# A transformer block on one core: another order of its first and last slots, and its dummy transposes laid out anew

**Trace summary.** The page is one execution under the profiler, slowest core; times in us unless marked ns, Lnnn a source line. Parts: engine busy times, 40 slices in busy tenths (PEclk is TensorE's granted clock), DMA queues, the critical chain, the costliest instruction groups (busy, mean ns, idle before and its releaser), DMA issues. The chain is left out here.

```text
span 1226.8 us, 37232 instructions
## 1 busy us (share of the span) xinstructions
PE 1195.1 (97%) x10428; PEld 913.0 (74%) x10428; DVE 1114.9 (91%) x3722; ACT 990.3 (81%) x2878; POOL 876.1 (71%) x1389
## 2 busy tenths in 40 slices
PE   7899999999999999999999999999999999999877
PEld 5577777777777777777777777777777777777666
DVE  5797999999999999999999999999999999999967
ACT  6888898888888888888888888798888888888621
POOL 2575667778777787777788777777867778777761
PEclk9999999999999999999999999999999999999989
DMA  5576656566555656555565665666656565666630
GB/s 106 138 182 168 174 151 162 152 162 168 152 154 146 169 148 175 151 155 160 142 174 148 164 162 146 154 156 162 167 149 161 140 166 156 156 156 153 160 81 22
DMA packets 132525, 185.58 MB, mean 151 GB/s; under 512 B 40200, under 2 KB 66784, under 8 KB 132320
## 3 DMA queue, kind: packets, MB, share of 16 engines
q1 hardware_dynamic: 82128, 98.99, 31.3%
q10 hardware_dynamic: 50192, 84.21, 26.5%
HBM read 11.10 MB, written 4.19 MB: 12 GB/s over the span
## 5 line engine op out<-in xcount | busy, mean ns | idle before, releaser
L599 POOL TENSOR_SCALAR sc<-sc,rinv 128x128 f32<-128x128 f32 (+3 forms) x1024 | 537.0, 542 | 292.9 <-DVE rinv L1081 289.7
L762 ACT ACTIVATE sc<-sc,negmax 128x384 f32<-128x384 f32 (+3 forms) x1024 | 562.8, 552 | 157.5 <-DVE negmax L1070 114.8
L1070 DVE CUSTOM_DVE_ANT_0 sc<-bank,mask 128x512 f32<-128x512 f32 (+3 forms) x1024 | 436.6, 485 | 71.0 <-issue 53.1
L251 PE MATMUL bank<-k_sb,q_sb 64*128 64x512 f32 (+3 forms) x2048 | 314.7, 444 | 5.5 <-ACT k_sb L783 2.5
L267 PE MATMUL bank<-pT,v 128*64 128x128 f32 x5120 | 309.9, 276 | 8.1 <-DMA pT<-squares 5.3
L267 PEld LDWEIGHTS bank<-pT,v 128*64 128x64 f32 x5120 | 279.0, 137 | 50.6 <-issue 45.8
L251 PEld LDWEIGHTS bank<-k_sb,q_sb 64*128 64x128 f32 x2048 | 167.6, 187 | 142.2 <-issue 100.3
L1091 DVE STREAM_TRANSPOSE squares<-sc 128x1024 f32<-128x1024 f32 (+1 forms) x192 | 194.7, 1042 | 4.7 <-DMA pT<-squares 2.2
L1091 DVE STREAM_TRANSPOSE w_in<-sc 128x1024 f32<-128x1024 f32 (+1 forms) x192 | 192.2, 1039 | 1.8 <-POOL sc L599 1.6
L762 ACT ACTIVATION_READ_ACCUMULATOR sc<-sc,negmax 128x1 f32 x1024 | 193.6, 189 | 0.0
L374 PEld LDWEIGHTS bank<-wo_sb,zT 128*128 128x128 f32 x1024 | 131.2, 192 | 9.8 <-issue 0.7
(11 more groups left out here) (131 smaller groups left out, 1670.9 us busy)
## 6 DMA issues: line engine op xcount, KB each, us to landing
pT<-squares ACTq DMA_DIRECT2D x512, 80.0 KB, 2.3
pT<-squares SPq DMA_DIRECT2D x512, 80.0 KB, 2.4
pT<-w_in SPq DMA_DIRECT2D x512, 80.0 KB, 2.5
pT<-w_in ACTq DMA_DIRECT2D x512, 80.0 KB, 2.5
x_in<-ttn_normalized_resid_pre SPq DMA_DIRECT2D x16, 256.0 KB, 3.6
x<-ttn_normalized_resid_pre SPq DMA_DIRECT2D x16, 256.0 KB, 3.1
out_x<-y_out SPq DMA_DIRECT2D x32, 128.0 KB, 2.5
w_in<-in_L_attn_Ks SPq DMA_DIRECT2D x2, 256.0 KB, 5.0
```

Of the source, the lines that this page charges most:

```text
L251: last = nc.tensor.matmul(to[a][:, at:at + m], q_sb[rows, hs % 2, P * i:P * i + P], k_sb[rows, hs % 2, 0:m], start=True, stop=True)
L599: last = nc.gpsimd.tensor_scalar(p, p, rinv[:, h % 2, a, i:i + 1], 1.0, ALU.mult, ALU.mult)
L762: last = nc.scalar.activation(p, p, ACT.Exp, scale=-1.0, bias=negmax[:, he % 2, a, i:i + 1], accum_out=rsum[:, he % 2, a, i:i + 1])
L1070: last = nc.vector.tensor_tensor_reduce(out=sc[:, h % 2, a, AT[i]:AT[i] + m], in0=bank_at[f"S{c}{a}", h][:, at:at + m], in1=mask[:, SEQ - ...
```

**Timings so far.**

- median of three runs: 1229.36 us (1229.16 to 1230.98)
- the profiled execution: 1228.53 us, of which the trace's span is 1226.8 us
- PE matmul busy: 1195.1 us, 97% of the span
- PE weight load busy: 913.0 us, 74%
- DVE busy: 1114.9 us, 91%
- ACT busy: 990.3 us, 81%
- POOL busy: 876.1 us, 71%

**Reference program.**

```
x = x + attention(layernorm(x))          # 16 heads of 64, causal, softmax, biases on q, k, v and out
x = x + ffn(layernorm(x))
ffn(x) = fp4(silu(fp4(x) Wg') * (fp4(x) Wu')) Wd'      # Wg', Wu', Wd' are the weights through fp4 too
fp4(v): each block of 16 values is scaled by its largest absolute value / 6, rounded to the grid
        0, 0.5, 1, 1.5, 2, 3, 4, 6 with its sign, and scaled back
```

**Modification.** No instruction that computes a result is added or removed, and the loop is untouched. The streams of PE, ACT, DVE, POOL and SP are written in another order ahead of the loop and behind it, and the dummy transposes behind the loop are redistributed: 88 in place of 90.

```
 PE, behind the loop
+            oproj(124)
             values(125)
             xq_turn(28)
             gate_up(28, 0)
             gate_up(28, 1)
             values(126)
-            oproj(124)
+            oproj(125)
+            oproj(126)
+            values(127)
             hq_turn(27)
-            oproj(125)
-            values(127)
-            oproj(126)
             oproj(127)
             xq_turn(29)
             warm_end(4)
             gate_up(29, 0)
             gate_up(29, 1)
-            warm_end(7)
+            down(27)
+            warm_end(14)
             hq_turn(28)
-            down(27)
-            warm_end(7)
+            warm_end(6)
             down(28)
-            warm_end(7)
+            warm_end(3)
...
-            warm_end(26)
+            warm_end(22)
...
 POOL, behind the loop
+            f_root(30)
+            f_root(31)
             hq8(28)
-            f_root(30)
             hq9(28)
-            f_root(31)
...
 DVE, behind the loop (one of the changed places)
+            turn(127, 0)
             f_stats1(29)
             f_stats2(29)
-            turn(127, 0)
...
```

More of the change, by code:

```diff
@@ L549, in _ @@
             moves(126)
+            moves(127)
             store(26)
-            moves(127)
             store(27)
@@ L917, in _ @@
             keys(0)
+            queries(1)
             keys(1)
-            queries(1)
             exp(0, 0, 0)
             exp(0, 1, 0)
+            exp(0, 0, 1)
+            keys(2)
+            exp(0, 1, 1)
             exp(0, 2, 1)
-            exp(0, 0, 1)
+            queries(2)
             exp(0, 2, 0)
[L925 to L928, removed]
+            take_v(0)
+            take_v(1)
             x_norm(1)
-            take_v(0)
+            take_v(2)
             exp(1, 0, 1)
-            take_v(1)
             take_x(1)
             exp(1, 1, 1)
+            exp(1, 0, 0)
+            exp(1, 2, 0)
             queries(3)
-            take_v(2)
+            exp(1, 1, 0)
+            exp(1, 2, 1)
+            keys(3)
+            exp(2, 0, 1)
             move(0, 2, 2)
[L938 to L941, removed]
+            move(0, 0, 2)
             exp(2, 0, 0)
-            exp(1, 1, 0)
-            move(0, 3, 3)
             exp(2, 1, 1)
@@ L948, in _ @@
             move(0, 1, 3)
-            exp(2, 0, 1)
             exp(2, 2, 1)
+            move(0, 3, 3)
+            move(0, 1, 2)
+            take_v(4)
             exp(2, 1, 0)
-            take_v(4)
+            move(0, 3, 2)
+            move(1, 2, 2)
+            exp(3, 0, 0)
+            move(0, 0, 3)
+            exp(3, 0, 1)
+            take_v(5)
             exp(2, 2, 0)
[L954 to L957, removed]
+            move(1, 0, 3)
+            move(0, 2, 3)
+            move(1, 1, 2)
+            take_v(6)
             keys(4)
-            exp(3, 0, 0)
-            move(0, 2, 3)
-            move(0, 0, 2)
+            move(1, 3, 2)
+            take_v(7)
+            move(1, 1, 3)
+            exp(3, 2, 1)
+            exp(3, 2, 0)
+            take_v(8)
             move(1, 0, 2)
[L963 to L966, removed]
             exp(3, 1, 0)
-            move(1, 1, 2)
+            exp(3, 1, 1)
             move(1, 3, 3)
@@ L1522, in _ @@
             hq3(28)
+            xq2(29)
+            xq3(29)
+            xq4(29)
             hq4(28)
@@ L1536, in _ @@
             swiglu1(29, 1)
+            f_bias(31)
             swiglu2(29, 1)
@@ L1539, in _ @@
             hq1(29)
-            f_bias(31)
             xl_scale(30)
             hq2(29)
+            xl_rec(30)
+            output(27)
+            xl_max(31)
+            xl_unit(30)
             hq3(29)
-            xl_rec(30)
+            xl_scale(31)
+            xl_exp(30)
             hq4(29)
[L1546 to L1550, removed]
+            xl_rec(31)
             xl_step(30)
+            xl_up(30)
+            xl_unit(31)
+            xl_down(30)
+            xl_set(30)
             hq5(29)
[L1553 to L1556, removed]
-            output(28)
[L1558 to L1563, removed]
+            xl_exp(31)
+            xl_step(31)
+            hq6(29)
+            xl_up(31)
+            swiglu1(30, 0)
+            xl_down(31)
+            output(28)
             swiglu2(30, 0)
             swiglu1(30, 1)
-            xl_down(31)
             xl_set(31)
@@ L1583, in _ @@
             hl_unit(31)
-            hl_down(30)
+            hl_set(30)
             hl_exp(31)
-            hl_set(30)
             hl_step(31)
-            output(29)
             hl_up(31)
@@ L1591, in _ @@
             hl_set(31)
+            output(29)
             output(30)
```

136 lines of the change are left out of this document (64 added, 72 removed).

**Outcome.** Faster: a run takes 0.74% less time than it did.

The changed kernel takes 1220.14 us (median of four runs, 1219.33 to 1220.89) against 1229.26 us for the kernel before, run beside it: ratio 0.9926, 95% interval [0.9913, 0.9939]. The forecast was 1221.3 us. The profiled execution took 1220.1 us, its span is 1218.4.

A forecast was written before the change was run, and what follows sets the result against it. PE's own work bounds the untouched loop; ACT's order of moves sets the time ahead of it, pair 127 behind it. 1228.53 - 2.0 - 5.3 - 0.8 = 1220.4 us profiled; with 0.83, 1221.3; range 1218.0 to 1226.5.

The forecast's parts named there:

- Move of pair 0, DVE's turn of pair 2: Ahead of the loop: ACT's last move near 43, DVE's turn near 46; gain 2.0 us, bounds nothing to 3.5.
- the reason why PE should follow: Ahead of the loop: PE's waits from 48 us on add up to 2.46 us, so 2.0 can be had.
- Whatever PE saves ahead of it arrives undiminished at its end: The loop is PE's own work and untouched, so the 2.0 us saved ahead of it arrive whole.
- Up to `residual(15)`: Behind the loop: pair 126's moves go while ACT stood at `take_xq(28)`, `values(127)` starts earlier; gain 5.3 us, bounds 2 to 5.7.
- Two signs: Behind the loop: `values(126)` without a wait over 1 us; wrong if `values(127)` waits for PE's order instead of its DMA.
- The clock: Rival: clock stays at half behind the loop, `values(126)` and `values(127)` take 4.54 us each; 4.1 us lost, 1225.4; chance 0.12.
- From `residual(15)`: Last stretch to the last `y_out`, 36.42 us before: gain 0.8 us, ends -1.5 and +2.
- The forecast collision: Behind `residual(15)`: DVE's `f_bias(31)` meets POOL's `hq8(28)`; alone it takes 0.15 us, beside POOL 1.63.
- the two terms that should cancel: Behind `residual(15)`: `f_bias(31)` slowed from 0.15 to 1.63 us beside POOL, against `xl_up(31)` returning from 1.85 to 0.42.
- no gain ahead of the loop: Rival: ACT's moves hold it up ahead of the loop as before, the 2.0 us go; 1223.3 us, chance 0.14.
- POOL against DVE: Rival: POOL's steps of duos 28 and 29 behind `residual(15)` block DVE, 6 us in all; 1227.3, no change; chance 0.07.
- the slower one: Rival: about 13 moves ahead of the loop cost ACT 1.06 us each uncovered, loop 13.8 us late; 1237 us, chance 0.05.

The follow-up runs named there:

- first-slot tries: Two kernels: the changed kernel with ACT's three moves spread in the first slot, 0.9940; the same with SP issuing pair 127's last two moves, 0.9926.
- the pair of kernels that part it from the rest: Kernel before with only ACT's new order behind the loop, ratio 0.9979; changed kernel with only ACT's old order there, ratio 0.9962.
- the first try of the last group: Changed kernel with ACT's three moves in a row spread among the exponentials in the first slot alone: 1220.20 us, ratio 0.9940.
- old counts: Changed kernel with the dummy transposes behind the loop put back to their counts of before: ratio 0.9936 to the kernel before.
- move ahead: Changed kernel with ACT's `move(126, 3, 3)` ahead of `take_xq(28)` and `move(127, 0, 3)` ahead of `tanh(28, 0)`: ratio 0.9951 to the kernel before.
- The two sets of the same kernel: The changed kernel measured twice, each time beside the kernel before: ratio 0.9926 (9.1 us gained), then 0.9953 (5.8 us).

**Why the prediction was right.**

*Move of pair 0, DVE's turn of pair 2:* forecast 43.3 and 46, found 42.27 and 44.71. The gain there was set at 2.0 and is larger. Over the three profiles with the old order ahead of the loop and the nine with the new one (the first-slot tries left out), pair 3's product starts at 70.52 and 67.49 us on average: 3.0. The profile of after was the latest of the nine (68.51). The term was mis-sized. So was the reason why PE should follow: of the 2.46 us of waits from 48 us on, which were to pay for the gain, only the 0.97 ahead of pair 0's product went; the 1.49 stays in nearly every profile. The rest of the 2.5 us by which that product starts earlier was won ahead of it, where the 2.21 us in pair 2's scores went; the forecast had that only in its upper bound.

*"Whatever PE saves ahead of it arrives undiminished at its end":* the means speak against this step. The same profiles have `scores(127)` at 1152.54 and 1150.74 on average: 1.8 of 3.0 arrive. PE's listed waits from 75 to 1148 us sum to 1.4 us on average with the old order (0.9 to 2.3) and 2.0 with the new one (1.4 to 3.0). That would be half of the 1.2 us; where the rest goes isn't settled. If so, the two errors cancelled to the forecast 2.0, which is luck. But from pair 3's product to `scores(127)` the three old profiles take 1081.6 to 1082.7 us and the nine new ones 1081.8 to 1084.4: the spreads overlap. In the two that the result compares, 2.23 us arrive as 2.09, and the time of the kernel with the new order ahead of the loop only, 2.7 us (1.6 to 3.7) less, is compatible with either.

*Up to `residual(15)`:* right in place and mechanism. Less the 2.1 us of the earlier start, the forecast put `values(126)` at 1170.4 and `values(127)` at 1176.2; found 1170.49 and 1176.16. That ACT's order does it is shown by the pair of kernels that part it from the rest. Two signs were wrong: `values(126)` still waits 1.61 us, because `gate_up(28)` ran faster at full clock and not because its move came late; and `values(127)` follows PE's order, a sign I had named against myself. By the trace's landing records the last DMA of pair 127 landed at 1175.80, only 0.36 us ahead, so the sum stood: the two limits nearly tie.

*The clock:* the rival was neither right nor empty. The first profile has full clock throughout, as has the first try of the last group; in the others it fell, down to 0.50, in some of the 4 us stretches behind the loop. `values(126)` took 2.40 us in all eleven with ACT's new order there, so the rival's 4.54 didn't come; `values(127)` took 3.12 and 4.07 in two. Their stretch to `residual(15)` spans 30.2 to 33.0 us, and the three over 32 (new order behind only, old counts, move ahead) are the three with a clock under 1.00 behind 1172 (0.77, 0.57, 0.72). The other eight have 30.2 to 31.5, six of them with a fall only ahead of 1172, so it is the late fall that goes with a long stretch. The two sets of the same kernel differ by 3.3 us in what they gain, their medians by 1.7 and those of the kernel before by 0.9; whether the clock makes that difference wasn't tested.

*From `residual(15)`:* 0.93 for 0.8. The forecast collision came, and the two terms that should cancel did: `f_bias(31)` takes 1.47 us more and `xl_up(31)` 1.43 less. But `xl_up(30)` takes 1.06 more, which the sum lacked, and `f_bias(30)` 0.54 less, so the other steps must have given about 0.7 us more than forecast: the number was right in part by luck. POOL's order proved worth nothing. *Dummies:* the old counts cost nothing in that stretch, as forecast.

*The rivals:* "no gain ahead of the loop", "POOL against DVE" and the slower one are excluded by the pieces of the span. In the slower one ACT's moves would have cost 13.8 us uncovered; pair 0's product came 2.5 us earlier.

**What to carry to other kernels.**

Where an in-order queue mixes transfers with copies that wait for another engine, first ask which transfers could already go. Letting the issues go ahead of a waiting copy was worth 3 to 4.5 us in its stretch here (2.6 in the times of the kernel with that alone), more than the other reorderings behind the loop gave in the last stretch (0.9). A saving ahead of a long, saturated loop need not arrive whole at the other end: in the means 1.2 of 3.0 us did not, though three profiles against nine don't settle that. And before a clock or a wait of one profile is made a cause, look at a second profile of the same kernel.

**What the runs showed of the hardware.**

Three DMA issues in a row on ACT took 2.17 to 2.30 us with the old order ahead of the loop and 3.09 to 3.73 with the new one, at the same code and beside eight issues of SP's in both (5.50 to 5.59 us with the old order, 5.63 to 6.75 with the new one). What lengthens them wasn't found. The granted clock behind the loop differs between executions of one kernel, 1.00 and 0.59 from 1160 to 1164, with waits of PE ahead of `values(125)` of 0.83 us in the one and of 1.89 and 0.36 us in the other.
